# Dummy bf16 matmuls in TensorE's waits of an integer attention

### What is the reference?

```python
x = x + _L0_xattn_ref(ctx_1024, _layernorm(x), ...)
x = x + _L0_attn_ref(_layernorm(x), w_qkv, b_qkv, w_proj, b_proj)
x = x + _L0_ffn_ref(_layernorm(x), ...)        # 8 experts
...                                            # three more layers

def fake_quant(x):                             # step from the global maximum
    s = maximum(max(abs(x)), 1e-08) / QMAX
    return clip(ste_round(x / s), -QMAX - 1.0, QMAX) * s

def _L0_attn_ref(x, w_qkv, b_qkv, w_proj, b_proj):
    qkv = fake_quant(x) @ fake_quant_weight(w_qkv).T + b_qkv
    qkv = fake_quant(qkv)
    q, k, v = ...                              # 16 heads of 16
    attn = einsum('bhnd,bhmd->bhnm', q * D ** (-0.5), k)
    a_int, s = quant_act_int(attn)             # global maximum again
    p = int_softmax(a_int, s)
    o = fake_quant(einsum('bhnm,bhmd->bhnd', p, v))
    return fake_quant(o) @ fake_quant_weight(w_proj).T + b_proj
```

### What was edited?

It adds nine calls of `keep_clock` in TensorE's program: 20, 7, 2, 12, 12, 2, 13, 13 and 8 matmuls, 89 by these counts. Nothing else changes. In the diff each hunk is cut to the lines around the new calls.

```diff
+            keep_clock(bk(0), 20)
             global_max()
+            keep_clock(bk(0), 7)
             pe.wait_ge(sem["norm_out"], 1)
...
             ins.then_inc(sem["xT_psum"], 1)
+            keep_clock(bk(0), 2)
             pe.wait_ge(sem["xT"], 1)
             pe.wait_ge(sem["small_done"], 2)
...
                 ins.then_inc(sem["qkv_psum"], 1)
+            keep_clock(bk(6), 12)
             global_max()
+            keep_clock(bk(6), 12)
 
             pe.wait_ge(sem["kbd_done"], 1)
...
             ins.then_inc(sem["vbd_psum"], 1)
+            keep_clock(bk(4), 2)
             pe.wait_ge(sem["kbd_done"], 2)
             pe.wait_ge(sem["kbd_upper"], 1)
...
                 ins.then_inc(sem["sc_psum"], 1)
+            keep_clock(bk(4), 13)
             global_max()
             pe.wait_ge(sem["vbd_done"], 1)
...
             pair_products(ptb_evacuated, lambda a, r: vbd[:, a, r, :], bk(0), ptb, "ob_psum")
+            keep_clock(bk(4), 13)
             global_max()
+            keep_clock(bk(4), 8)
             pe.wait_ge(sem["ob_done"], 1)
```

### What did one profiled run look like?

How to read it: one execution, slowest core, us unless ns; L and a number is a source line. 1 busy time by engine, 2 the same in 40 slices (tenths; PEclk the granted TensorE clock), 3 DMA queues, 4 the chain that set the end, 5 groups by cost and what they waited for, 6 DMA issues and landing times.

```text
span 487.1 us, 8361 instructions
## 1 busy us (share of the span) xinstructions
PE 415.5 (85%) x3276; PEld 319.0 (65%) x3276; DVE 341.8 (70%) x870; ACT 193.6 (40%) x406; POOL 64.4 (13%) x88
## 2 busy tenths in 40 slices
PE   0998899999999997431878987899999897999996
PEld 0897788888898887210433442566666554699995
DVE  5496899977667622689972235888995687876764
ACT  3464723513523101112400112887885043256761
POOL 4128068590000000000010000000000100000000
PEclk9999999999999999555957999999999998999999
DMA  8990200000000200997061589514203200009910
GB/s 270 353 256 2 87 1 1 1 1 0 2 0 1 86 1 21 384 377 254 1 210 49 182 280 357 213 50 131 89 3 98 77 1 1 0 8 339 306 41 24
DMA packets 37177, 55.55 MB, mean 114 GB/s; under 512 B 1016, under 2 KB 31240, under 8 KB 37136
## 3 DMA queue, kind: packets, MB, share of 16 engines
q1 hardware_dynamic: 37136, 54.99, 33.6%
HBM read 54.72 MB, written 0.26 MB: 113 GB/s over the span
## 4 chain that ended last, share of the span: by engine, by line
PE 66%; DVE 21%; issue 8%; ACT 3%; POOL 1%; DMA 1%; POOLq 0%; DVEq 0%
PE bank L1676 11%; PE scores L1639 9%; PE scores L2186 6%; PE scores L1998 4%; PE bank L2032 3%; PE scores L1658 3%; PE scores L2204 2%; PE bank L2014 2%; PE bank L2204 2%; PE scores L1571 2%; PE scores L2014 2%; PE scores L1928 2%; PE bank L1692 1%; PE scores L1888 1%; PE bank L1678 1%
## 5 line engine op out<-in xcount | busy, mean ns | idle before, releaser
L660 ACT ACTIVATE sb_prob<-scores,sb_nmax 128x1024 f32<-128x1024 f32 x16 | 17.8, 1113 | 56.3 <-DVE sb_nmax L970 56.2
L1639 PE MATMUL scores<-sb_cols_hi,sb_qs 128*128 128x512 f32 x128 | 38.7, 404 | 1.1 <-ACT sb_prob L662 1.1
L522 POOL TENSOR_TENSOR sb_rstd<-sb_var,sb_half 128x2 f32<-128x2 f32 x8 | 5.6, 704 | 242.5 <-DVE sb_var L864 242.4
L1534 PE MATMUL scores<-sb_identb 128*128 128x512 bf16 x88 | 21.8, 403 | 12.7 <-DVE sb_pt L1214 12.7
L964 DVE TENSOR_REDUCE sb_mx<-scores 128x1 f32<-128x1024 f32 x16 | 19.6, 1223 | 15.8 <-PE scores L1644 15.7
L1676 PE MATMUL bank<-sb_pt,sb_ctx 128*128 128x256 f32 x128 | 29.0, 379 | 0.0
L1639 PEld LDWEIGHTS scores<-sb_cols_hi,sb_qs 128*128 128x128 f32 x128 | 22.9, 188 | 6.4 <-ACT sb_prob L662 1.3
L1676 PEld LDWEIGHTS bank<-sb_pt,sb_ctx 128*128 128x128 f32 x128 | 23.7, 190 | 2.9
L1534 PEld LDWEIGHTS scores<-sb_identb 128*128 128x128 bf16 x88 | 8.9, 104 | 25.4 <-issue 17.2
L821 ACT ACTIVATE sb_arena_q<-scores,sb_cols 128x128 f32<-128x128 f32 x64 | 21.6, 373 | 6.1 <-PE scores L2186 4.9
L1998 PE MATMUL scores<-sb_xnt,sb_arena_q 32*128 32x512 f32 x128 | 18.2, 639 | 3.4 <-DVE sb_mxd L1323 2.9
(11 more groups left out here) (510 smaller groups left out, 1176.7 us busy)
## 6 DMA issues: line engine op xcount, KB each, us to landing
sb_ctx<-in_ctx SPq DMA_DIRECT2D x6, 1024.0 KB, 7.4
sb_xnt<-in_ctxt SPq DMA_DIRECT2D x8, 512.0 KB, 4.1
sb_ring<-in_w1b SPq DMA_DIRECT2D x4, 1024.0 KB, 8.0
sb_ring<-in_w2b SPq DMA_DIRECT2D x4, 1024.0 KB, 9.9
sb_wA<-in_w1b SPq DMA_DIRECT2D x4, 1024.0 KB, 5.1
sb_wA<-in_w2b SPq DMA_DIRECT2D x4, 1024.0 KB, 8.3
sb_ring<-in_w2a SPq DMA_DIRECT2D x3, 1024.0 KB, 7.5
sb_ring<-in_w1a SPq DMA_DIRECT2D x2, 1024.0 KB, 7.2
```

The source lines that it names most:

```text
L1534: mm(bank, identb[:, :], identb[:, :].unsqueeze(1).broadcast_to([P, 4, P]), start=True, stop=True)
L1639: mm(bk(j), qs[k % 2][:, part, c, :], columns[:, c, j * 512:(j + 1) * 512], start=n == 0, stop=n == 3 * KC - 1)
```

### How fast was the old version?

| | before |
|---|---|
| median of three runs | 489.38 us (489.19 to 493.21) |
| profiled execution | 488.86 us, span 487.1 us |
| mean granted clock of TensorE | 0.939 |
| TensorE (PE) busy | 415.5 us, 85% |
| VectorE (DVE) busy | 341.8 us, 70% |
| ScalarE (ACT) busy | 193.6 us, 40% |
| granted clock, 190 to 200 us | 0.80 |
| granted clock, 200 to 230 us | 0.50 |
| granted clock, 230 to 240 us | 0.82 |
| granted clock, 240 to 250 us | 0.69 |
| granted clock, 250 to 260 us | 0.50 |
| granted clock, 260 to 487 us | 0.99 |

### What was predicted before the run?

VectorE was taken to carry the chain, with TensorE in short pieces mostly at half clock. The terms 2.2 - 0.7 + 3.3 gave 4.8 us off, so 484.6 us, with a range of 482.3 to 487.7 us.

### Did it help?

Faster: a run takes 1.1% less time than it did.

| | before | after |
|---|---|---|
| median | 491.29 us (489.19 to 494.78, 4 runs) | 486.75 us (485.83 to 487.69, 4 runs) |
| ratio | | 0.9886, 95% interval 0.985 to 0.9922 |
| profiled execution | 488.86 us, span 487.1 us | 485.83 us, span 484.1 us |
| mean granted clock | 0.939 | 0.967 |
| TensorE busy | 415.5 us | 429.6 us |

The change makes the kernel about 1.1% faster. A fourth run of the kernel before, at 494.78 us, has moved its median from 489.38 to 491.29 us. The two profiled executions differ by 3.0 us in span; the ratio stands for some 5.6 us.

The account below looks back on a forecast made before the run.

Parts of the forecast that it names:

- The pieces in the attention: Up to the softmax wait: at full clock four maximum products shorten by about 0.25 us each, q, k, v products by about 0.9 us.
- The restart behind the softmax: Behind the softmax wait: the clock falls as before, 22 existing dummies started 2 us sooner may end late; 0.7 us taken off.
- The stretch behind the attention: 8-row bias products and eight dummies, 12.3 us at half clock, take about 6 at full; up to 4.3 us, 3.3 us counted.
- 8-row products might let the clock fall again: Behind the attention: 2.00 busy us of 8-row products had left the clock at 0.50, so 3.3 us counted, not 4.3 us.
- the wait for VectorE: Behind the attention: at full clock VectorE's normalised rows, ready at 256.6 us, decide instead of TensorE's work; gain up to 4.3 us.

### Why was the prediction right, and where it was off?

**The main cause.** The kernel became 1.1% faster. The change gains by a full clock of TensorE (granted clock 1.00, where it had been 0.50) behind the integer attention, and less by one inside it. Before the change, the bias products of 8 rows and eight dummies that follow the fourth maximum ran at half clock, and they, not VectorE, decided when the expert layer could start. Dummies, which are matmuls whose result nobody reads, around that maximum alone (21 of the 89) brought that start 3.9 us forward and made the kernel 0.7% faster (ratio 0.9927, 0.9896 to 0.9958); the other 68 alone brought it 1.0 us forward and moved the time by nothing measurable (0.9981, 0.9944 to 1.0018). All 89 brought it 5.3 us forward, from 66.6 to 61.3 us behind the attention's start, and a second pair of profiles showed 66.9 and 61.3 us. The forecast was 2.2 us less 0.7 us in the attention and 3.3 us behind it, 4.8 us, with this as its larger part.

**The pieces in the attention: right in kind and size.** The forecast took about 1.65 us up to the softmax. From the attention's start to the first rounding after the softmax wait (L711) it took 35.5 us before and 33.8 us after, 1.7 us. Each product for a maximum fell from 0.81 to 0.50 us, 0.3 us where 0.25 had been taken. Dummies in waits of 0.6 to 4.6 us kept the clock at 1.00 from 192 us until TensorE went idle in the softmax, and delayed no real work there.

**The restart behind the softmax: near in size, with a cause that isn't shown.** The forecast took off 0.7 us because the 22 old dummies, started sooner, might end late. In the first pair of profiles they took 7.38 us instead of 6.66 us, ScalarE's first tile had been ready before, and 0.5 us of the gain went: from that first rounding to the fourth maximum 15.44 us against 14.90 us. In the second pair both kernels had late dummies, 7.73 us against 7.36 us, and the same stretch took 15.80 us against 15.42 us. So the unchanged kernel pays about as much in some executions, and a variant that has the same dummies up to here, with five more only in the fifth layer, took 14.90 us. The charge of 0.7 us was near what one pair shows, in part by luck.

**The stretch behind the attention: right, with a size that varies.** From the fourth maximum to the expert layer's transposes it took 16.1 us before, in both profiles, and 12.0 and 11.6 us after: 4.1 to 4.5 us, of which the forecast had 3.3 us and some 0.5 us more among the pieces of the attention. Two variants with all nine added runs, one with 18 old dummies for 22 in the softmax and one with five more in the fifth layer, took 13.6 and 13.3 us, which leaves 2.6 to 2.8 us. In both the last four 8-row instructions took 3.41 us, at half clock throughout. The forecast had said that 8-row products might let the clock fall again. They did: in the first profile of the changed kernel TensorE was busy without a gap, the clock went from 1.00 to 0.50 at about 250.3 us, the first four 8-row instructions took 1.91 us instead of 3.71 us, the last four 2.66 us instead of 3.41 us, and the eight old dummies took 3.53 us as before. VectorE had the rows ready some 0.7 us before the transposes started, so the wait for VectorE, which the forecast named as the bound, was nearly reached.

**What failed: that the gain passes whole to the end.** The forecast added its terms and took nothing off, or on, for the layers behind. In the first pair of profiles 5.4 us at the start of the expert layer became 3.0 us of span; in the second pair the spans differ by 7.3 us, of which 3.1 us stand in the sixth layer. In the fifth layer of the changed kernel's first profile TensorE had 0.94 us of work in 3 us, the clock fell, and eight products took 3.58 us instead of 1.99 us, though neither they nor the waits ahead of them had changed. With five more dummies in that wait they took 1.99 us, but the time of the kernel (486.4 us) can't be told from that of the change: in that profile half clock had met the expert layer's products instead (2.08 us for 1.13 us). The changed kernel's second profile shows the same two numbers without the five dummies, so it isn't shown that they kept the clock. The same in the kernel before: its two profiles spanned 487.1 and 491.6 us, and 3.3 us of that stood in the sixth layer, where half clock made 20 old dummies last 6.95 us instead of 4.48 us.

**And so the base was off.** The forecast subtracted from 489.38 us, the median of three runs. In 23 further runs the same kernel had a median of 492.3 us. Taken from 491.29 us, the median that the change was compared with, 4.8 us give 486.5 us, and 486.75 us was measured; the ratio of 0.9886 (0.985 to 0.9922) stands for 5.6 us, with some 2 us to either side. The forecast time of 484.6 us was 2.2 us too low, within its range of 482.3 to 487.7 us, and 1.9 us of that is the base. That the size came so near is in part luck: no term of the forecast stands for the falls of the clock from the expert layer on, and the two pairs of profiles differ by 3.0 and 7.3 us. How much of the 1.1% is the 5.3 us and how much is that the changed kernel met fewer falls of the clock further on isn't settled: its four profiles with all the added runs of dummies had a sixth layer of 77.9 to 78.3 us, the four others one of 77.9, 80.6, 81.1 and 81.2 us.

The Trainium skill, "TensorE: Matmul & The Clock Gate", Part 1, states that the activity window behind the clock is free-running and doesn't start anew with a kernel, so that the point of change varies from run to run. By that rule the same program can meet half clock in other places from one execution to the next, and the traces agree: the fifth layer of the changed kernel took 29.6 us in one execution and 27.9 us in another, at clocks of 0.50 and 1.00 at its first products.

The Trainium skill, in the same part of that page, states that in the kernels measured for it this activity monitor set only two clock ratios, half and full. The traces agree: whole stretches stand at 0.50 or 1.00, and a value between them, such as 0.57 from 250 to 252 us, stands where the clock changed within those 2 us.

### What carries over to other kernels?

Dummies pay where real matmuls follow the wait and are on the chain of work that ends last: ask first which stretch behind them runs at half clock and decides the end, and place the dummies to reach it; here 21 of 89 brought 3.9 of 5.3 us in the profiles compared. Count old dummies that stand ahead of real work as work: at half clock 8 take 3.5 us, and a run sized for a wait at full clock becomes the wait when the clock rises late. Here the clock fell in a wait in some executions and not in others, and the times of the kernel before scattered by 1%. Where that is so, take the base from many runs, and compare stretches between two markers rather than spans.

### What did the runs show of the hardware that wasn't expected?

- In the kernel before, matmuls of 8 rows and 512 or 256 columns in float32 kept TensorE busy without a gap from 248.6 to 257.4 us at a clock of 0.50 which did not rise. In the changed kernel, started at 1.00, they let it fall (250.3 us).
- The 22 dummies of 128 rows behind the softmax wait started at 0.50 and raised the clock before they ended in all seven profiles that have them (6.30 to 7.73 us, where 22 at half clock would take 9.7 us, an estimate from 0.44 us for one). Eight such dummies took 3.5 us at half clock, and in two profiles the clock was still at 0.50 over 4 us after their end.
- A thin stretch that leaves the clock alone in one execution lets it fall in another: 0.94 us of work in 3 us before the fifth layer's products, at 1.00 behind it in one profile of the changed kernel and 0.50 in the other. It cost 1.6 us.
- In 23 executions one unchanged program scattered from 488.7 to 493.8 us in two groups, of 5 and 18.
